# Graph kernel: the count matrix becomes the stationary operand of the propagation rounds

**Trace summary.** How to read it: one execution, slowest core, us unless ns; L and a number is a source line. 1 busy time by engine, 2 the same in 40 slices (tenths; PEclk the granted TensorE clock), 3 DMA queues, 4 the chain that set the end, 5 groups by cost and what they waited for, 6 DMA issues and landing times.

```text
span 1542.5 us, 40571 instructions
## 1 busy us (share of the span) xinstructions
PE 1407.6 (91%) x11335; PEld 905.3 (59%) x11335; DVE 1073.3 (70%) x2886; ACT 696.6 (45%) x1208; POOL 819.6 (53%) x810
## 2 busy tenths in 40 slices
PE   1599999999999999999999999999689999999998
PEld 1466555555656565555555555555585666666665
DVE  9877776777677767777777777775683666666664
ACT  1555555555555555555555555554282222222221
POOL 6577777777777777777777777775120000000000
PEclk9599999999999999999999999999699999999999
DMA  1433333332333333332333333332000000000000
GB/s 44 121 66 62 62 62 63 61 64 60 64 62 64 62 64 62 62 62 62 63 63 62 62 63 61 64 62 45 11 0 1 1 1 0 0 0 0 0 0 11
DMA packets 132216, 69.41 MB, mean 45 GB/s; under 512 B 99724, under 2 KB 118803, under 8 KB 132190
## 3 DMA queue, kind: packets, MB, share of 16 engines
q0 software_dynamic: 25088, 38.59, 12.8%
q1 hardware_dynamic: 106338, 29.99, 9.4%
q10 hardware_dynamic: 764, 0.50, 0.1%
HBM read 64.73 MB, written 4.27 MB: 45 GB/s over the span
## 4 chain that ended last, share of the span: by engine, by line
PE 32%; POOL 27%; DMA 14%; issue 14%; SPq 6%; DVE 6%; ACT 1%; POOLq 0%; DVEq 0%; ACTq 0%
POOL work L470 27%; PE psum L1342 23%; DMA work<-q_tab,idx 9%; DMA idx<-idx_d 6%; SPq L373 6%; PE psum L1173 3%; PE psum L1292 2%; PE psum L1326 1%; DVE stats L689 1%; DVE work L960 1%; ACT C L634 1%; PE psum L1200 1%; PE psum L1223 1%; PE psum L1193 0%; PE psum L1214 0%
## 5 line engine op out<-in xcount | busy, mean ns | idle before, releaser
L470 POOL DMA_INDIRECT work<-q_tab,idx x784 | 773.7, 987 | 245.1 <-issue 221.9
L1342 PE MATMUL psum<-C,sT 128*96 128x512 bf16 (+3 forms) x1750 | 363.5, 357 | 1.8 <-ACT C L634 1.8
L591 ACT ACTIVATE work<-psum 128x500 bf16<-128x500 f32 x392 | 230.1, 587 | 146.2 <-DVE C L841 72.2
L1342 PEld LDWEIGHTS psum<-C,sT 128*96 128x96 bf16 (+1 forms) x1750 | 204.2, 123 | 134.0 <-issue 38.5
L841 DVE TENSOR_TENSOR C<-work,C 128x500 bf16 x392 | 169.2, 432 | 143.8 <-issue 136.1
L825 DVE TENSOR_SCALAR work<-iota_c,key 128x500 bf16<-128x500 f16 x784 | 245.1, 376 | 0.0
L1223 PE MATMUL psum<-work 128*128 128x500 bf16 x784 | 239.8, 374 | 0.0
L1200 PE MATMUL psum<-work,w2s 64*128 64x512 f32 x392 | 222.0, 647 | 0.0
L1173 PE MATMUL psum<-identb,work 128*64 128x128 bf16 x2352 | 169.3, 222 | 56.4 <-DMA work<-q_tab,idx 53.6
L1173 PEld LDWEIGHTS psum<-identb,work 128*64 128x64 bf16 x2352 | 138.9, 110 | 105.6 <-DMA work<-q_tab,idx 105.5
L1193 PE MATMUL psum<-w3s,work 128*128 128x64 f32 x1568 | 198.4, 270 | 0.0
(11 more groups left out here) (154 smaller groups left out, 1244.7 us busy)
## 6 DMA issues: line engine op xcount, KB each, us to landing
work<-rel_d SPq DMA_DIRECT2D x196, 96.0 KB
work<-q_tab,idx POOLq DMA_INDIRECT x784
work<-p_tab SPq DMA_DIRECT2D x392, 12.0 KB
idx<-idx_d SPq DMA_DIRECT2D x196, 2.0 KB
q_tab<-work SPq DMA_DIRECT2D x1, 768.0 KB, 4.9
p_tab<-work SPq DMA_DIRECT2D x1, 768.0 KB, 6.0
q_tab<-work SPq DMA_DIRECT2D x1, 432.0 KB, 4.4
p_tab<-work SPq DMA_DIRECT2D x1, 432.0 KB, 7.3
```

Source lines behind the costliest of these rows:

```text
L470: G.indirect_dma_start(out=gat[:, q, j, :, :].rearrange("p k f -> p (k f)"), out_offset=None, in_=q_tab, in_offset=bass.IndirectOffsetOnAx ...
L591: A.activation(cst[:, u, :], CP[u][:, 0:PCOLS], ACT.Copy).then_inc(cst_made[u], 1)
L1342: last = T.matmul(banks[par][0:3 * FEAT, 0:w], y3[tp][0:k, b, :, :].rearrange("p k f -> p (k f)"), C[0:k, b * NODES + at:b * NODES + at + ...
```

**Starting point.**

| | before |
|---|---|
| median of 3 runs | 1542.79 us (1541.56 to 1547.1) |
| span of the profiled execution | 1542.5 us |
| mean granted TensorE clock | 0.975 |
| TensorE busy | 1407.6 us (91%) |
| VectorE busy | 1073.3 us (70%) |
| ScalarE busy | 696.6 us (45%) |
| busy time of L1342, the product with `C` | 363.5 us in 1750 matmuls |

**Reference program.**

```python
h = jnp.maximum(_layernorm(x, axis=-1), 0.0)
deg = jnp.maximum(jax.ops.segment_sum(ones, row, num_segments=n), 1.0)
w = jax.lax.rsqrt(deg[row] * deg[col])
out = h
for _ in range(10):
    out = jax.ops.segment_sum(w[:, None] * out[col], row, num_segments=n)
    out = out * 0.9 + h * 0.1
x = x + out / gamma
```

**Patch.** The operands of the product change places: a 128x128 block of `C` is stationary and the 96 feature columns of a block of nodes move, so that the result has nodes on partitions at once. A chunk is now five blocks of nodes in one PSUM bank, and a round has five chunks of 125 matmuls. The three parts are added by one reduction of VectorE from PSUM. The split of the raw sums, the turning matmuls and ScalarE's part in the rounds are gone. Rows of the turned `C` are padded to a pitch of 3128 columns and its last block to 128 rows. The scan of `C` for its maximum now follows each of the five chunks.

```diff
-FIRST = [0, 4, 8, 12, 16, 19, 22, BLOCKS]
-CHUNKS = len(FIRST) - 1
-GATHER_AT = [12, 14, 14, 14, 18, 20, 20]
+GROUP = 5
+CHUNKS = BLOCKS // GROUP
+FIRST = [GROUP * n for n in range(CHUNKS + 1)]
+PITCH = -(-NODES // 8) * 8
...
-SCAN_AFTER = [0, 1, 2, 3, CHUNKS - 1]
-SCANS = len(SCAN_AFTER)
+SCANS = CHUNKS
...
             def copy_block(w, s, k):
+                if k < P:
+                    V.memset(stage[s][:, k * HI:P * HI], 0.0)
                 V.tensor_copy(stage[s][:, 0:k * HI], C[:, bass.ds(w * (P * HI), k * HI)]).then_inc(staged, 1)
...
-            def chunk_out(t, n, par):      # ScalarE
...
-                A.activation(osb[par][:, 0, 0:w], banks[par][0:3 * FEAT, 0:w], ACT.Copy).then_inc(o_hi, 1)
-                act.wait_ge(o_rest, q + 1)
-                A.activation(osb[par][:, 1, 0:w], rest[:, 0:w], ACT.Copy).then_inc(o_mid, 1)
...
-            def chunk_out(t, n, par):      # VectorE
...
-                V.tensor_tensor(rest[:, 0:w], banks[par][0:3 * FEAT, 0:w], osb[par][:, 0, 0:w], ALU.subtract).then_inc(o_rest, 1)
-                dve.wait_ge(o_mid, q + 1)
-                V.tensor_tensor(osb[par][:, 2, 0:w], rest[:, 0:w], osb[par][:, 1, 0:w], ALU.subtract).then_inc(o_out, 1)
...
-            def new_y(t, n, par, src_par, last=False):
-                chunk_out(t, n, par)
+            def new_y(t, n, src_par, last=False):
...
-                dve.wait_ge(r_done, q + 1)
+                dve.wait_ge(o_done, q + 1)
...
-                rv = banks[2 + par][0:rows, 0:k * FEAT].rearrange("p (b f) -> p b f", f=FEAT)
+                parts = banks[n][:, 0:GROUP * 3 * FEAT].rearrange("p (b k f) -> p b f k", k=3, f=FEAT)
...
+                V.tensor_reduce(yr, parts, AX.X, ALU.add).then_inc(bank_read, 1)
+                dve.wait_ge(bank_read, q + 1)
-                step(V.tensor_tensor(yb, rv, c, ALU.mult))
+                step(V.tensor_tensor(yv, yr, c, ALU.mult))
...
-            def gather_groups(t, n, par):
...
-                        last = T.matmul(banks[2 + par][0:k, o * FEAT:(o + 1) * FEAT], osb[par][:, part, o * P:o * P + k], sum3[0:3 * FEAT, :],
-                                        start=part == 0, stop=part == 2)
...
+            def node_group(t, tp, n, blocks, first, final):
+                for m in range(FIRST[n], FIRST[n + 1]):
+                    o = (m - FIRST[n]) * 3 * FEAT
+                    for b in blocks:
+                        last = T.matmul(banks[n][:, o:o + 3 * FEAT], C[:, b * PITCH + m * P:b * PITCH + (m + 1) * P],
+                                        y3[tp][:, b, :, :].rearrange("p k f -> p (k f)"),
+                                        start=first and m == FIRST[n] and b == blocks[0],
+                                        stop=final and m == FIRST[n + 1] - 1 and b == blocks[-1], skip_group_check=True)
+                return last
             def iteration(t, tp):
                 for n in range(CHUNKS):
...
-                        last = T.matmul(banks[par][0:3 * FEAT, 0:w], y3[tp][0:k, b, :, :].rearrange("p k f -> p (k f)"),
-                                        C[0:k, b * NODES + at:b * NODES + at + w], start=b == 0, stop=b == BLOCKS - 1)
...
+                    if later(t, 1):
+                        pe.wait_ge(bank_read, CHUNKS * (t - 1) + n + 1)
+                    if n == 0 and later(t, 1):
+                        pe.wait_ge(y_made, CHUNKS * t - 1)
+                        node_group(t, tp, n, range(0, BLOCKS - GROUP), True, False)
+                        pe.wait_ge(y_made, CHUNKS * t)
+                        node_group(t, tp, n, range(BLOCKS - GROUP, BLOCKS), False, True).then_inc(o_done, 1)
+                    else:
+                        node_group(t, tp, n, range(0, BLOCKS), True, True).then_inc(o_done, 1)
```

More of the change, by code:

```diff
@@ L38 @@
 EPS = 1e-5
-FIRST = [0, 4, 8, 12, 16, 19, 22, BLOCKS]
-CHUNKS = len(FIRST) - 1
-GATHER_AT = [12, 14, 14, 14, 18, 20, 20]
-def columns(n):
-    return FIRST[n] * P, min(FIRST[n + 1] * P, NODES) - FIRST[n] * P
-SCAN_AFTER = [0, 1, 2, 3, CHUNKS - 1]
-SCANS = len(SCAN_AFTER)
-SCAN = -(-NODES * BLOCKS // ((ITERS - 2) * SCANS) // 2) * 2
+GROUP = 5
+CHUNKS = BLOCKS // GROUP
+FIRST = [GROUP * n for n in range(CHUNKS + 1)]
+PITCH = -(-NODES // 8) * 8
+assert (BLOCKS - 1) * PITCH + BLOCKS * P <= CCOLS
+SCANS = CHUNKS
+SCAN = -(-PITCH * BLOCKS // ((ITERS - 2) * SCANS) // 2) * 2
 assert SCAN * (ITERS - 2) * SCANS <= CCOLS
@@ L152, in build @@
         TMPF = r.at
-        osb = [r.take(3 * 512 // 2).bitcast(BF16).rearrange("p (k n) -> p k n", k=3)[0:3 * FEAT] for _ in range(2)]
-        rest = stage[0].bitcast(F32)[0:3 * FEAT, 800:800 + 512]
         r = Region(sT[:, :])
         y3 = [r.take(BLOCKS * 3 * FEAT // 2).bitcast(BF16).rearrange("p (b k f) -> p b k f", k=3, f=FEAT) for _ in range(2)]
-        yv = r.take(4 * FEAT).rearrange("p (b f) -> p b f", f=FEAT)
-        yr = r.take(4 * FEAT).rearrange("p (b f) -> p b f", f=FEAT)
-        sum3 = r.take(FEAT // 2).bitcast(BF16)
+        yv = r.take(GROUP * FEAT).rearrange("p (b f) -> p b f", f=FEAT)
+        yr = r.take(GROUP * FEAT).rearrange("p (b f) -> p b f", f=FEAT)
         tmpf = work[:, TMPF:TMPF + BLOCKS * FEAT].rearrange("p (b f) -> p b f", f=FEAT)
@@ L234, in build @@
         staged, turned, turn_a, turn_d = sem("staged"), sem("turned"), sem("turn_a"), sem("turn_d")
-        m_done, m_read, ones_set = sem("m_done"), sem("m_read"), sem("ones_set")
+        m_done, m_read = sem("m_done"), sem("m_read")
         v2, sd2, dmx, sdd = sem("v2"), sem("sd2"), sem("dmx"), sem("sdd")
-        o_hi, o_rest, o_mid = sem("o_hi"), sem("o_rest"), sem("o_mid")
-        y_set, o_done, o_out, r_done, y_made = sem("y_set"), sem("o_done"), sem("o_out"), sem("r_done"), sem("y_made")
+        y_set, o_done, y_made, bank_read = sem("y_set"), sem("o_done"), sem("y_made"), sem("bank_read")
         y_step, gathers_begun = sem("y_step"), sem("gathers_begun")
@@ L283, in turned_cols @@
         def turned_cols(w, lo, n):
-            return C[:, bass.ds(w * NODES + lo, n)]
+            return C[:, bass.ds(w * PITCH + lo, n)]
         FILLS = [("hT", n) for n in range(7)] + [("src", c) for c in range(2)] + [("pq", n) for n in range(7)] + \
@@ L628, in _, with turn_out @@
             act.wait_ge(edges_done, 1)
-            def turn_out(w, s, k):
+            def turn_out(w, s):
                 act.wait_ge(turned, w + 1)
@@ L633, in turn_out @@
                     lo, hi = SPLIT[f][0] * P, min(SPLIT[f][1] * P, NODES)
-                    ins = A.activation(turned_cols(w, lo, hi - lo)[0:k, :], bankb[4 * s + f][0:k, 0:hi - lo], ACT.Copy)
+                    ins = A.activation(turned_cols(w, lo, hi - lo), bankb[4 * s + f][:, 0:hi - lo], ACT.Copy)
                 ins.then_inc(turn_a, 1)
@@ L639, in _ @@
             for w in range(ALONE):
-                turn_out(w, 0, P)
+                turn_out(w, 0)
             act.wait_ge(v2, 1)
@@ L644, in _ @@
                 for u in range(4):
-                    turn_out(4 * m + u, u % 2, P)
-            turn_out(BLOCKS - 1, 0, LASTN)
-            def chunk_out(t, n, par):
[L651 to L655, removed]
-                A.activation(osb[par][:, 0, 0:w], banks[par][0:3 * FEAT, 0:w], ACT.Copy).then_inc(o_hi, 1)
-                act.wait_ge(o_rest, q + 1)
-                A.activation(osb[par][:, 1, 0:w], rest[:, 0:w], ACT.Copy).then_inc(o_mid, 1)
[L660 to L668, removed]
+                    turn_out(4 * m + u, u % 2)
+            turn_out(BLOCKS - 1, 0)
             act.wait_ge(flag2_set, 1)
@@ L959, in copy_block, with turn_out @@
                     dve.wait_ge(turned, w - 1)
+                if k < P:
+                    V.memset(stage[s][:, k * HI:P * HI], 0.0)
                 V.tensor_copy(stage[s][:, 0:k * HI], C[:, bass.ds(w * (P * HI), k * HI)]).then_inc(staged, 1)
-            def turn_out(w, s, k):
+            def turn_out(w, s):
                 dve.wait_ge(turned, w + 1)
-                V.tensor_copy(turned_cols(w, 0, TD * P)[0:k, :].rearrange("p (f n) -> p f n", f=2),
-                              psum_b[0:k, 4 * s:4 * s + 2, 0:TD * P // 2]).then_inc(turn_d, 1)
+                V.tensor_copy(turned_cols(w, 0, TD * P).rearrange("p (f n) -> p f n", f=2),
+                              psum_b[:, 4 * s:4 * s + 2, 0:TD * P // 2]).then_inc(turn_d, 1)
             V.tensor_scalar(deg, DEG, 1.0, None, ALU.max).then_inc(dmx, 1)
@@ L996, in _ @@
             V.tensor_scalar(cf, dinv, BETA / GAMMA, None, ALU.mult).then_inc(scales_made, 1)
-            for k in range(3):
-                q = slice(k * FEAT, (k + 1) * FEAT)
-                V.tensor_copy(sum3[q, :], identb[q, q]).then_inc(ones_set, 1)
             with dve.Fori(1, BLOCKS // 4 - 1) as m:
@@ L1002, in _ @@
                     copy_block(4 * m + u + 1, (u + 1) % 2, P)
-                    turn_out(4 * m + u, u % 2, P)
+                    turn_out(4 * m + u, u % 2)
             for w in range(4 * (BLOCKS // 4 - 1), BLOCKS - 2):
```

(88 more changed lines are left out.)

**Effect.** The edit saved 5.9% of the run time.

The kernel after takes 1451.33 us (median of 4 runs, 1447.25 to 1454.86) against 1544.45 us before: a ratio of 0.9406, 95% interval 0.9384 to 0.9428.

What follows compares the result with a forecast made beforehand. TensorE was taken to bound the propagation rounds. The sum was 1542.8 - 33 (rounds) - 2 (end) - 1 + 1 (waits for split parts mostly gone, last block filled) = 1508 us, range 1496 to 1528.

Steps and rivals of the forecast that it cites:

- the pace setter: Propagation rounds: TensorE stays the limit, VectorE under 5 us against 6.8 us of matmuls per chunk; 33 us saved in ten.
- the end after the last matmul: From the last matmul run to the span's end, 7.0 us: copies, subtractions and turning matmuls go, about 2 us less.
- the price of a load and matmul pair: New rounds: 128-column load plus 96 moving columns takes 54 ns; 625 make 33.9 us, saving 3.3 us a round.
- Both durations behind the 15 ns: Chain groups used for the unhidden load price: transposes at 67 ns each, 512-column matmuls at 221 ns each.
- a small cost in the turning stage: Turned count matrix: filling its last block adds under 1 us.
- The rival of a reloaded loop: TensorE's longer loop body must be loaded again each pass: round 38.8 us, time 1557 us; slower by over 0.5%: 0.09.

**Why the prediction was too cautious: weight loads are hidden, and the old rounds hid a dear block.**

**The main cause of the gain is the count of moving columns.** It fell from 78,125 to 60,000 a round, which is worth 75.5 of the 92.0 us that the ten rounds lost, and the 128-column weight loads that came in exchange cost next to nothing: a pair of load and matmul starts 42.5 ns after the one before it, and 40 ns of that are its columns.

**The direction and the pace setter were right.** The forecast was 33 us less in the rounds, with TensorE as their limit. TensorE sets the rounds before and after. VectorE's chunk of one reduction (0.66 us), six steps (0.33 us each) and a scan (1.17 us) fits under the 5.3 us of a chunk's matmuls, and the end after the last matmul went from 7.0 to 5.3 us, where 2 us less was forecast.

**The step that failed is the price of a load and matmul pair.** The prediction took 54 ns: some 39 ns of columns and 15 ns of weight load that isn't hidden. Measured, pairs start 42.5 ns apart, 40 ns of columns (96 at 2.4 GHz) and 2.5 ns. Over 625 pairs that is 26.6 us a round instead of 33.9, 73 us in ten rounds. With only 32 of the 96 columns moving, pairs started 25 ns apart, so a 128-column load fits in at most 25 ns and disappears behind the columns of another matmul. This is the main cause of the miss. The Trainium skill, "TensorE: Matmul & The Clock Gate", section "Architectural detail: the array is 16× 32×32, not 1× 128×128", says that the engine can pull weight loads ahead of matmuls in flight; the trace agrees, with 42.5 ns for 96 columns. The Trainium skill, "TensorE: Matmul & The Clock Gate", section "Back-to-back issue gap", gives N/2.4 + 2.5 ns as the isolated gap of a matmul of N columns at full clock, and about 131 ns for pairs of load and matmul in a stream at 512 columns. The pairs of this case, a stream too, keep to the first at 96 columns (42.5 ns) and at 512 (216 ns), and not to the second; the measurement decides.

**Both durations behind the 15 ns held something else.** The transposes took 67 ns because their stationary operand takes every 25th element: with neighbouring elements they took 56 ns. The 25 matmuls of 512 columns came out at 221 ns because the starts around one of them, the last block with 53 rows, were late by 0.256 us; the others start 216 ns apart, 213 of it columns. (The true mean of the starts is 228 ns: the piece of the chain that was divided begins 0.15 us behind the first start.) A mean over a run of instructions was read as the price of each. With 56 and 216 ns the same working gives 0.417 ns a column and 2.7 ns a load.

**That 53-row block was the part of the old rounds that the prediction didn't see.** The matmuls around it started 91, 128 and 37 ns late, 0.256 us in each of 70 chunks, 18 us. The change fills the block to 128 rows, which the prediction charged as a small cost in the turning stage. The old kernel with that fill alone took 1527.4 us, 0.8% less than before, and its rounds 12.9 us less. In the new form the block is visited 250 times: with 53 rows there, the new kernel took 1494.6 us in place of 1451.3, and its rounds 49.4 us more. Without the fill the change would have gained about half as much. Not every smaller number of rows does this: the old turning matmuls have 96 rows among products of 128, and the starts at these joins are late by some 20 ns a chunk in all. The Trainium skill, "TensorEngine Tiling (Array Packing)", section "Key Properties", says that going from one tiling mode to another drains TensorE; late starts of 0.21 to 0.26 us around a block of 53 rows agree with it, though no run here shows that a mode was changed.

**The rival of a reloaded loop was half right.** The prediction named the loading of the loop's code on each pass as a way to end slower, with a round of 38.8 us, and put it at nothing in its sum. The code was loaded anew: 56 packets of instructions came in place of 8, more than the 50 that the kernel with all ten rounds written out brought for its longer code. Nearly all of that went on behind the matmuls. Only the jump back at the loop's end stopped TensorE, three times for 2.8 to 3.3 us, with a packet of instructions beginning in each stop, and the granted clock was 0.50 after each. The old kernel's loop jumped back at the same places without a packet of instructions and without such a stop, which points to the reload. With the rounds written out, the kernel took 1427.5 us (ratio 0.9274 to before) and the rounds 265.8 us instead of 282.4; 1.7 us of these 16.6 are a stretch at half clock at the start of the rounds, which is not the jumps'. That the miss in the rounds was no larger than 57 us was luck: the pairs were priced 73 us too dear, and the 16.6 us that were left out took part of it back. The Trainium skill, "Runtime: NRT & Kernel Launch", section "Instruction fetch mechanics", says that a taken branch to code that isn't held forces a fetch before execution goes on; the trace agrees, with these three stops at the jumps and none in the straight code.

**The account of the rounds.** They went from 374.4 to 282.4 us, 92.0 us less:

| term | us |
|---|---|
| moving columns: 78,125 to 60,000 a round, at 2.4 a ns | -75.5 |
| 741 turning matmuls (the other 9 come behind the last product), 25 ns apart | -18.5 |
| the 53-row block, 70 x 0.256 | -17.9 |
| 2.5 ns for each of 4500 more matmuls | +11.3 |
| stops at the jumps, and half clock after them and at the start | +16.6 |
| left over in the old rounds: half clock at their start too (1.7), one wait of 0.9 us, small joins of the chunks; not tested singly | -8.0 |

The first term is the plain one. With 96 feature columns stationary, a quarter of the 128 columns of the array stood empty; with 128 columns of the matrix stationary and the 96 moving, it is full. The prediction saw this saving and took 73 us of it back with load time that does not exist: it had ten rounds at 339 us, and 6250 pairs at 42.5 ns make 265.6.

**What to carry to other kernels.**

When operands change places, count moving columns first: put the operand that fills the array on the stationary side, and price a pair by the distance between two starts of a like pair in the trace, not by a mean over a run, which also holds joins and odd blocks. Fill a ragged last block with zeros, above all where it is visited often: one 53-row block in 25 cost 0.21 us per visit beside matmuls of 42.5 ns. When a loop's body grows to thousands of instructions, look for a stop at its jump back and for the clock after it.

**What the runs showed of the hardware that was not expected.**

- A stationary operand of every 25th element set a pace of 67 ns for 128 columns; one of neighbouring elements 56 ns. An odd start of the row (a pitch of 3125 elements) made no difference at 42.5 ns.
- With 32 columns moving, pairs started 25 ns apart at full clock and 27 ns apart at half clock, so there is a least distance near 25 ns at full clock that is not the columns, which take 13.3 ns.
- A stop of about 3 us in the middle of dense matmuls was followed by 3.4 us at a granted clock of 0.50, in which pairs started 80 ns apart, the time of their 96 columns at 1.2 GHz. This is not so each time: with the rows of the matrix unpadded, the first of three such stops, 3.1 us, was followed by a granted clock of 1.00.
